# Layer 2's gathers in another order, expert shares carried in the mixing rows, bias sums behind the tiles' sums, and layer 3's prefetches ahead of its stores

## The diff under test

Four things are changed. (1) SyncE starts layer 2's gathers as soon as the batch order is written (a semaphore of its own, `order_new`), ahead of the rest of the table. The first gather of unit q comes before the weight load of its first pass; the x and the mixing rows of sorted group g are gathered in unit g + 1, so those of the last group in unit 7 and not in unit 9. (2) The shares are stored behind the 1056 numbers of each batch's mixing row, copied with it into `sorted3_scratch`, and read back from there by four DMAs per group, which wait for the group's eight row copies; the eight share gathers per group are gone. (3) VectorE's bias sums are taken out of the stretch before pass 1, and given out behind the sums of passes 3 to 16 by a list of quotas. (4) In layer 3 SyncE issues the loads of the next group before it waits for the stores of this one.

```diff
 def write_order(dve):
+    dve.wait_ge(order_mm, 1)
+    dve.tensor_scalar(table[0:1, 0:TARGETS], ps[7][...], ...).then_inc(order_new, 1)
...
-        def sort_mixed(sp, g, batches):
+        def sort_rows(sp, g, batches):
             for s in range(GT * TB):
                 sp.dma_start(sorted3_d[GT * TB * g + s:GT * TB * g + s + 1], mixed3_d[bass.ds(batches[s], 1)])\
-                  .then_inc(sorted3_out, 16)
+                  .then_inc(rows_in[g], 16)
+
+        def load_coef(sp, g):
+            sp.wait_ge(rows_in[g], 16 * GT * TB)
+            src = sorted3_d[GT * TB * g:GT * TB * (g + 1), AGG:].rearrange("(t b) (r e) -> b r t e", t=GT, e=E2)
+            for k in range(TB):
+                sp.dma_start(coef_sorted[k * S:(k + 1) * S, tile_of(g):tile_of(g) + GT, :], src[k])\
+                  .then_inc(coef_in[g], 16)
...
-            sp.wait_ge(table_done, 1)
-            batches = batch_values(0)
+            sp.wait_ge(order_new, 1)
             for q in range(1, UNITS + 1):
-                experts = [sp.value_load(...) for p in range(first_pass(q), last_pass(q) + 1)]
-                if q > 1:
-                    load_w1(sp, first_pass(q), experts[0])
-                    batches = batch_values(slot_of(q, 0))
+                batches = batch_values(slot_of(q, 0))
                 gather_cond(sp, q, batches)
                 if q == 1:
-                    load_w1(sp, first_pass(q), experts[0])
-                if not SORTED <= q < UNITS:
-                    g = sorted_of(q)
+                    sp.wait_ge(table_done, 1)
+                    sp.wait_ge(w1_out, 16 * (GROUPS - 2))
+                    for p in (E2, E2 + 1):
+                        load_w1(sp, p)
+                    sp.wait_ge(x1_out, 16 * SORTED)
+                    sp.wait_ge(coef_out, 16 * TB)
+                elif q < UNITS:
+                    load_w1(sp, first_pass(q))
+                g = q - 1
+                if g == DENSE:
+                    batches = batch_values(GT * TB * g)
+                if g < SORTED:
                     gather_x(sp, g, batches)
-                    gather_coef(sp, g, batches)
-                    load_w1(sp, last_pass(q), experts[1])
-                    sort_mixed(sp, g, batches)
-            sp.wait_ge(sorted3_out, 16 * (SLOTS + 1))
+                    if q > 1 and last_pass(q) > first_pass(q):
+                        load_w1(sp, last_pass(q))
+                    sort_rows(sp, g, batches)
+                    load_coef(sp, g)
+            load_w1(sp, PASSES - 2)
+            load_w1(sp, PASSES - 1)
+            sp.wait_ge(sorted3_out, 16)
             sp.dma_start(rowbias_d[3].rearrange("(b o) -> b o", o=S), sorted3_d[:, S * S:AGG]).then_inc(rows3_out, 16)
             sp.wait_ge(bias_new, E2 * GT * GROUPS)
...
                 def last(G):
-                    prefetch(sp, G)
+                    if G.later(1):
+                        prefetch(sp, G.later(1))
                     store_y(sp, G)
+                prefetch(sp, V0)
                 layer(sp, 3, last)
...
+                    write_order(dve)
                     write_table(dve, link)
-                    for k in range(E2 * GT):
-                        add_expert_bias(dve, 0, at, coef, k)
...
-                    bias_sorted(0, range(E2 * GT))
-                    turns = {0: range(0, 1), 1: range(1, 3), 2: range(3, 4), 3: range(4, 6)}
+                    quota = [1, 1, 1, 1, 1, 2, 1, 2] + [2] * 16 + [1, 2, 1, 2, 0, 0, 0, 0]
+                    given = 0
                     for p in range(E2, PASSES):
...
                         for tt in range(GT):
                             add_expert(dve, p, tt, x_at[tt], coef_pass[:, p, tt:tt + 1])
-                            if q < SORTED:
-                                bias_sorted(sorted_of(q) + 1, turns[2 * (p - first_pass(q)) + tt])
+                            n = quota[GT * (p - E2) + tt]
+                            if n:
+                                dve.wait_ge(x_new, 4 * GROUPS + GT * p + tt + 1 + FIRST)
+                                add_biases(given, given + n)
+                            given += n
```

More of the change, by code:

```diff
@@ L169, in build @@
     rowbias_d = nc.dram_tensor("rowbias_scratch", [4, ROWS], F32, kind="Internal").ap()
-    mixed3_d = nc.dram_tensor("mixed3_scratch", [B, AGG], F32, kind="Internal").ap()
-    sorted3_d = nc.dram_tensor("sorted3_scratch", [B, AGG], F32, kind="Internal").ap()
+    mixed3_d = nc.dram_tensor("mixed3_scratch", [B, AGG + S * E2], F32, kind="Internal").ap()
+    sorted3_d = nc.dram_tensor("sorted3_scratch", [B, AGG + S * E2], F32, kind="Internal").ap()
     x1_d = nc.dram_tensor("x1_scratch", [B, S, D], F32, kind="Internal").ap()
     c2_d = nc.dram_tensor("c2_scratch", [B, P, C * S], F32, kind="Internal").ap()
-    coef_d = nc.dram_tensor("coef_scratch", [B, S, E2], F32, kind="Internal").ap()
     w1_d = nc.dram_tensor("w1_scratch", [E2, P, 2 * C * D], F32, kind="Internal").ap()
@@ L280, in build @@
         xs_in = [sem(f"x_sorted_in{g}") for g in range(SORTED)]
+        rows_in = [sem(f"rows_sorted_in{g}") for g in range(SORTED)]
+        coef_in = [sem(f"coef_in{g}") for g in range(SORTED)]
         w1_in = [sem(f"w1_in{e}") for e in range(E2)]
@@ L304, in build @@
         gate_sub, top_done, bias_new, x_new = sem("gate_sub"), sem("top_done"), sem("bias_new"), sem("x_new")
-        c2_sum, coef_done, order_done, table_done = (sem("cond_gate_sum"), sem("coef_done"), sem("order_done"),
-                                                     sem("table_done"))
+        c2_sum, coef_done, order_done, table_done, order_new = (
+            sem("cond_gate_sum"), sem("coef_done"), sem("order_done"), sem("table_done"), sem("order_new"))
         coef_new = sem("coef_new")
@@ L829, in sort_batches, with write_order @@
                                      op1=ALU.mult, accum_out=order).then_inc(order_done, 1)
+        def write_order(dve):
+            dve.wait_ge(order_mm, 1)
+            dve.tensor_scalar(table[0:1, 0:TARGETS], ps[7][0:1, ORDER_AT:ORDER_AT + TARGETS], 0.0, float(B - 1),
+                              ALU.max, ALU.min).then_inc(order_new, 1)
         def write_table(dve, link):
@@ L850, in write_table @@
             link(dve.tensor_scalar(row[:, T_AT:TABLE], cut[:, 1, 0:EXTRA], float(GT), None, ALU.mult))
[L851 to L854, removed]
+            dve.tensor_copy(table[0:1, E_AT:TABLE], row[0:1, E_AT:TABLE]).then_inc(table_done, 1)
         def cond_lo(pool, G, tt):
@@ L955, in store_w1, with load_w1 @@
                          w1[:, e, :, c, :].bitcast(F32)).then_inc(w1_out, 16)
-        def load_w1(sp, p, e):
+        def load_w1(sp, p):
+            e = sp.value_load(table[0:1, expert_at(p):expert_at(p) + 1], min_val=0, max_val=E2 - 1)
             sp.wait_ge(pre_mm, 2 * (p - E2) + 2)
@@ L1002, in route_sync @@
                 load_piece(sp, n, par, piece)
-            sp.dma_start(sorted3_d[SLOTS:B], mixed3_d[TB * GT * DENSE:TB * GT * SORTED]).then_inc(sorted3_out, 16)
+            sp.dma_start(sorted3_d[SLOTS:B, 0:AGG], mixed3_d[TB * GT * DENSE:TB * GT * SORTED, 0:AGG])\
+              .then_inc(sorted3_out, 16)
             sp.wait_ge(coef_done, 1)
-            sp.dma_start(coef_d.rearrange("(t b) r e -> (b r) t e", b=TB), coef[:, :, :]).then_inc(coef_out, 16)
+            dst = mixed3_d[:, AGG:].rearrange("(t b) (r e) -> b r t e", b=TB, e=E2)
@@ L1006, in route_sync @@
+            for k in range(TB):
+                sp.dma_start(dst[k], coef[k * S:(k + 1) * S, :, :]).then_inc(coef_out, 16)
             for tt in range(GT):
                 sp.wait_ge(c2_out[tt], 16 * SORTED)
-            sp.wait_ge(x1_out, 16 * SORTED)
-            sp.wait_ge(w1_out, 16 * (GROUPS - 2))
             sp.wait_ge(gate_mm, 2 * GROUPS)
-            sp.wait_ge(table_done, 1)
-            batches = batch_values(0)
+            sp.wait_ge(order_new, 1)
             for q in range(1, UNITS + 1):
-                experts = [sp.value_load(table[0:1, expert_at(p):expert_at(p) + 1], min_val=0, max_val=E2 - 1)
-                           for p in range(first_pass(q), last_pass(q) + 1)]
-                if q > 1:
-                    load_w1(sp, first_pass(q), experts[0])
-                    batches = batch_values(slot_of(q, 0))
+                batches = batch_values(slot_of(q, 0))
@@ L1019, in route_sync @@
                 gather_cond(sp, q, batches)
                 if q == 1:
-                    load_w1(sp, first_pass(q), experts[0])
-                if not SORTED <= q < UNITS:
-                    g = sorted_of(q)
-                    gather_x(sp, g, batches)
-                    if q == 1:
-                        sp.wait_ge(coef_out, 16)
-                    gather_coef(sp, g, batches)
-                    load_w1(sp, last_pass(q), experts[1])
-                    sort_mixed(sp, g, batches)
@@ L1130, in store_mixed @@
                 if L == 2:
-                    eng.dma_start(mixed3_d, agg[:, L, :]).then_inc(agg_out, 16)
```

(40 more changed lines are left out.)

## What the kernel has to compute

```python
# layer k:  x = x + ffn_k(cond_k(x, cond_128, ...))
# cond 1, 2, 3: a 32x32 mixing matrix per batch, and a row bias
att = softmax(net(embedding)); agg_w = einsum('bk,koi->boi', att, weight[..., 0]); agg_b = att @ bias_k
out = einsum('boi,bih->boh', agg_w, x) + agg_b[:, :, None]
# ffn 2
pre = einsum('bsd,edf->ebsf', h, w1) + b1          # 3 experts
act = stack([tanh(pre[0]), gelu(pre[1]), silu(pre[2])])
expert_out = einsum('ebsf,efd->ebsd', act, w2) + b2
gate_scores = softmax(concat([h, ratio]) @ gate_w + gate_b)
top_val, top_idx = top_k(gate_scores, 2); top_val = top_val / (sum(top_val) + 1e-8)
for i in range(2):
    j = top_idx[:, 0, i]                            # one expert pair per batch
    moe_out += top_val[..., i:i+1] * expert_out[j, batch_idx]
# ffn 3: a dense layer with scaled weights
```

## Baseline

| | |
|---|---|
| median of 3 runs | 560.97 us (560.78 to 565.05) |
| profiled execution, time / span | 567.28 us / 565.4 us |
| TensorE busy | 504.8 us (89% of the span) |
| VectorE / ScalarE / GpSimd busy | 258.6 / 209.9 / 214.2 us |
| mean granted TensorE clock | 0.938 |
| a weight load of layer 2 (2048 KB), issue to landing | 8.1 us, median of 16 |

### Its profile

How to read it: one execution, slowest core, us unless ns; L and a number is a source line. 1 busy time by engine, 2 the same in 40 slices (tenths; PEclk the granted TensorE clock), 3 DMA queues, 4 the chain that set the end, 5 groups by cost and what they waited for, 6 DMA issues and landing times.

```text
span 565.4 us, 10057 instructions
## 1 busy us (share of the span) xinstructions
PE 504.8 (89%) x3122; PEld 452.2 (80%) x3122; DVE 258.6 (46%) x653; ACT 209.9 (37%) x380; POOL 214.2 (38%) x165
## 2 busy tenths in 40 slices
PE   8889999999999997996799998999980569999887
PEld 7578988999999997984688887888870559887676
DVE  3865565577776773486305334252200411533222
ACT  2532123232333320360444817447382065632210
POOL 3245566444334432122123424223332031555634
PEclk8879999999999996898999999999995699999989
DMA  7975853256576530503858575685972440012323
GB/s 295 261 251 145 243 201 90 60 159 197 200 210 193 188 115 37 170 5 115 279 205 320 166 252 186 205 296 160 319 275 72 154 116 2 13 39 65 83 64 108
DMA packets 58162, 92.06 MB, mean 163 GB/s; under 512 B 20120, under 2 KB 41240, under 8 KB 56040
## 3 DMA queue, kind: packets, MB, share of 16 engines
q1 hardware_dynamic: 56944, 88.02, 49.4%
q10 hardware_dynamic: 1168, 3.42, 1.8%
HBM read 72.74 MB, written 18.95 MB: 162 GB/s over the span
## 4 chain that ended last, share of the span: by engine, by line
PE 55%; SPq 22%; issue 10%; DVE 5%; ACT 3%; DMA 2%; ACTq 1%; POOL 0%; DVEq 0%
PE bank L407 15%; PE bank L419 10%; PE bank L511 5%; PE bank L376 5%; SPq L989 5%; SPq L969 5%; PE bank L369 5%; PE bank L528 5%; SPq L976 4%; SPq L983 4%; PE bank L473 3%; SPq L922 2%; PE bank L463 2%; PE bank L434 2%; ACT act_f L604 2%
## 5 line engine op out<-in xcount | busy, mean ns | idle before, releaser
L528 PE MATMUL bank<-w_rows,act_hi 128*128 (+1 forms) x304 | 98.5, 406 | 27.9 <-DVE x_rows L708 22.7
L511 PE MATMUL bank<-cond_hi,w_rows 128*128 128x256 f32 x608 | 113.9, 288 | 0.0
L1741 POOL TENSOR_TENSOR act_lo<-act_f,act_hi 128x512 fp32r<-128x512 f32 x38 | 50.5, 1328 | 137.3 <-ACT act_hi L614 137.3
L511 PE MATMUL bank<-cond_lo,w_rows 128*128 128x256 f32 x304 | 89.6, 295 | 13.7 <-issue 5.1
L859 POOL TENSOR_TENSOR cond_lo<-cond_f,cond_hi 128x512 fp32r<-128x512 f32 x48 | 72.5, 1510 | 77.0 <-ACT cond_hi L536 73.4
L511 PEld LDWEIGHTS bank<-cond_hi,w_rows 128*128 128x128 f32 x608 | 98.0, 198 | 0.4
L528 PEld LDWEIGHTS bank<-w_rows,act_hi 128*128 128x128 f32 x304 | 57.3, 193 | 41.5 <-DVE x_rows L708 23.1
L871 POOL TENSOR_TENSOR x_rows<-x_rows,ffn_bias 128x512 f32<-128x512 f32 (+1 forms) x48 | 63.8, 1329 | 62.9 <-DVE act_f L738 55.6
L604 ACT ACTIVATE act_f<-bank,small 128x256 f32 (+1 forms) x148 | 60.5, 470 | 62.7 <-PE bank L511 59.4
L511 PEld LDWEIGHTS bank<-cond_lo,w_rows 128*128 128x128 f32 x304 | 60.1, 198 | 17.8 <-issue 11.7
L536 ACT ACTIVATE cond_hi<-cond_f 128x512 fp32r<-128x512 f32 x48 | 30.1, 627 | 99.8 <-DVE cond_f L646 51.1
(11 more groups left out here) (188 smaller groups left out, 691.1 us busy)
## 6 DMA issues: line engine op xcount, KB each, us to landing
w_rows<-w_scratch SPq DMA_DIRECT2D x16, 2048.0 KB, 8.1
windows<-in_windows SPq DMA_DIRECT2D x12, 512.0 KB, 5.9
stage<-in_w SPq DMA_DIRECT2D x12, 512.0 KB, 4.8
w_scratch<-w_rows SPq DMA_DIRECT2D x6, 1024.0 KB, 5.5
cond_f<-c_scratch SPq DMA_DIRECT2D x72, 64.0 KB, 3.0
x_rows<-in_x SPq DMA_DIRECT2D x8, 512.0 KB, 7.0
x_scratch<-x_rows SPq DMA_DIRECT2D x7, 512.0 KB, 6.1
c_scratch<-cond_rows SPq DMA_DIRECT2D x14, 256.0 KB, 4.1
```

Of the source, the lines that this page charges most:

```text
L511: mm = pe.matmul(ps[SIDE[k]][:, (f % 2) * GR:(f % 2 + 1) * GR], (w1h, w1l)[a][:, p % E2, c, f * P:(f + 1) * P], (ch, cl)[w][q % 2][:, c, : ...
L528: mm = pe.matmul(ps[OUT[tt]][:, :], (ah, al)[a][p % 2][:, c, tt * P:(tt + 1) * P], rhs, start=(c == 0 and (a, w) == THREE[0]), stop=(c == ...
L1741: pool.tensor_tensor(al[p % 2][:, 2 * k:2 * k + 2, :], af[:, 2 * k:2 * k + 2, :], ah[p % 2][:, 2 * k:2 * k + 2, :].bitcast(F32), ALU.subtr ...
```

## Measured

Run time went up by 3.5%.

The kernel after takes 583.2 us (median of 4 runs, 580.55 to 591.29); the kernel before, run again beside it, takes 562.65 us (560.78 to 565.05). The ratio is 1.035, with a 95% interval of 1.028 to 1.042: it became slower by 3 to 4%. One of the four runs after (591.29 us) was a slow one; without it the median is 582.6 us. The profiled execution after has a time of 582.62 us and a span of 580.7 us. The one before took 567.28 us, 4.6 us over its median, so the two traces lie 15.3 us apart and not 20.6.

The account below looks back on a forecast made before the run. In layer 2 TensorE, the busy engine, was taken to follow SyncE's queue of transfers. The sum was 561 - 11.5 (hole) + 4 (late biases) - 4.9 (layer 3), about 548.5 us; predicted 548 us, range 537 to 558.

Parts of the forecast that it names:

- the size of that wait: Layer 2, SyncE: share loads wait 2 to 4 us after the last row copy, plus 2 us of issue.
- SyncE's period: Layer 2: SyncE's time per unit, 24.1 us before, was to stay near 24.5 us.
- the earlier start of the gathers: Layer 2, SyncE: the order's earlier start is used up by the share loads' cost per unit.
- this way to a slower kernel: Layer 2: copies land in 7.4 us, TensorE starves for weights, about 570 us; slower by over 1% had 0.06.
- The tail of layer 2: Last biases end in pass 16; SyncE waits for them before layer 3's weights, bias and first mixing tiles: 4 us lost.
- The hole: Layer 2: TensorE's 22.7 us wait behind VectorE in pass 13 goes by issuing in unit 7; 11 to 12 us regained.
- pass 16's weight load: Layer 2: behind unit 7's 15 us of issue, it lands some 10 us after TensorE would want it.
- Layer 3's prefetches ahead of the stores: Layer 3, SyncE: issuing prefetches before stores takes away 4.9 us of waits.
- the bias sums' new places: Layer 2, VectorE: taking early biases from its path helps little, since the weights set the pace.

## Afterwards

### Why the prediction was wrong

**The main cause: SyncE's one queue stands still for the row copies.** After the change SyncE loads a group's shares from mixing rows that it has just had copied, and it has to wait until the copies land: 39.9 us in seven waits. SyncE issues every weight load too, so each wait pushes the next unit's weights back. Its queue was full before the change (23.5 us per unit on average, with no wait in its list from 283 to 403 us). With the waits a unit takes 27.3 us, and TensorE waits 36.8 us for weights. With the four share loads moved one unit later, and nothing else changed, the kernel took 548.4 us and not 583.2. With the eight old share gathers put back it took 563.4 us. So the wait costs more than the whole change adds (20.6 us), and the kernel without it is faster than the one before.

The Trainium skill, "DMA: Bandwidth & Descriptors", section "Anatomy of one DMA — SWDGE (gpsimd) path", says that the DMA engines themselves do not wait on semaphores, and that the wait is made on the issuing sequencer before dispatch. The section describes the path of transfers that GpSimd issues. The trace agrees for SyncE's, with no issue from 292.6 to 299.2 us while SyncE waits.

**The step that failed: the size of that wait, and so SyncE's period.** The prediction read 2 to 4 us of landing behind the last copy, and 2 us of issue for the four share loads, and set them against the eight gathers that go (3.8 us). By these numbers a unit of 24.1 us becomes one of 24.3 to 26.3 us. It took the low end, "near 24.5", let the earlier start of the gathers pay for that, and so put the new way of the shares at nothing in its sum. Measured were 5.7 us of waiting per group and 27.3 us per unit, and 19.8 us for the whole term: 583.2 us, against 563.4 with the shares gathered as before.

The landing was read from a row (1.6, 4.2 and 7.4 us, least, median and most) that mixes the row copies with layer 3's loads of mixing tiles. The copies alone took 3.5, 5.0 and 7.0 us before, and 1.8, 7.5 and 9.7 us after the change. Before, one weight load of 2 MB had been issued just ahead of them, and the one before that 15 to 17 us earlier. After it both weight loads of a unit are issued about 5 us apart (281.76 and 286.74) and the copies right behind. In the kernel with the share loads one unit later these two loads are about 7 us apart, and with the share gathers put back 9 us or more; there the copies' median from 283 to 403 us was 5.3 and 5.1 us, against 7.9 us in the kernel after. This speaks for the crowded loads as the reason of the late landing; no run changed their distance alone, so it is not shown.

The prediction named this way to a slower kernel: 7.4 us of landing, 5 us more per unit, 30 us in all, about 570 us, with little weight. The mechanism is the one that came. Its numbers do not agree with each other, though: 30 us on top of its own 548.5 us would be 578.5 us, near what was measured.

**The tail of layer 2 was mis-sized.** The prediction put 4 us on the last biases ending in pass 16, since layer 3's weights and mixing tiles are loaded behind them. It is 10.1 us: with these loads moved ahead of the wait the kernel took 573.1 us. The weights take some 6 us to land behind the wait, ScalarE stands 11.9 us and TensorE 6.3 us. TensorE then goes on at a granted clock of 0.52 for the 3.9 us of its first mixing (1.00 before), whose matmuls take 3.75 us and not 1.95.

**The hole was judged rightly.** VectorE's wait for the last group's x and shares, 22.7 us on TensorE, was forecast to give back 11 to 12 us and not all of itself. In the kernel before, with only this group's gathers moved to unit 7, the time fell by 11.2 us to 551.8 us; a wait of 10.8 us for unit 8's gathered rows takes the rest. The prediction had named pass 16's weight load as some 10 us late; in the kernel after TensorE does wait 10.0 us for weights at pass 16.

**Layer 3's prefetches ahead of the stores gave nothing that the runs could tell, where 4.9 us were forecast.** The wait of TensorE for mixing tiles did go. But SyncE needs about 9.8 us per group for its stores and loads (558.5 less 519.2 us, over four groups), and TensorE 7.4 us, so SyncE sets the end. With the old order put back, TensorE waited 6.0 us and SyncE's last stores were issued at 578.0 us; with the new order the last x is ready 7.3 us early and the last stores are issued at 577.5 us. The times are 584.1 and 583.2 us. The wait was slack in TensorE, not time on the path.

**The sum, by measured parts:** 562.7 us before, less 11.2 for the last group, plus 19.8 for the shares in the rows, plus 10.1 for the late biases, plus nothing for layer 3, is 581.4 us; measured were 583.2. The parts were measured from different bases, so that 1.8 us left over is no finding. With the share loads one unit later, layer 3's loads ahead of the bias wait, and all else of the change kept, the kernel took 535.9 us, 0.951 of the time before. So the rest of the change, taken together, gains; what the bias sums' new places and the earlier start of the gathers do, each by itself, no run shows.

### What to carry to other kernels

Where one sequencer issues everything and has no idle time, a wait in it delays every transfer behind it; here 34.8 of 39.9 us of waiting came back when it was moved away. When a change replaces issues by a wait, compare the issue time saved with the landing time under the load that the new order makes, and move the dependent transfer behind work that is due anyway. A wait of the compute engine is only worth removing if the queue that paces the stage is not itself at its limit: look at whether the last store is issued right after the last result or long after.

### What the runs showed that was not expected

A small copy's landing depended on what was issued just ahead of it. The row copies of 4.5 KB landed after 1.8 us at the least and 9.7 us at the most in the kernel after, with 2 MB weight loads in flight. The 64 KB gathers of x took 1.9 us (median) in the kernel before, where eight other gathers lay between the weight load and them, and 7.2 us in the kernel after, where they come right behind a weight load. With the share gathers put back they stood at the same place and took 6.5 us, though the second weight load was 9 us or more behind the first; so it is the load ahead of them that counts here, and not the distance of the two.

Taking 5.7 us of waiting per group out of the queue gave 34.8 us, nearly all of the 39.9 us of wait. TensorE then needed 22.5 us per unit, less than the 23.7 us of the kernel before (294.3 to 412.9 us for five units), and SyncE's period was 21.1 us (280.5 to 386.2 us).
